# Row sums taken inside the first product, last low halves on VectorE, three gates' tokens ahead of the state in p = 4 steps

**Trace summary.** One profiled execution on the slowest core, in us unless ns is written; L12 is line 12 of the kernel. 1 busy time (PEld: TensorE's weight loads), 2 busy tenths in 40 slices (PEclk: granted clock), 3 DMA queues, 4 the chain that ended last, 5 costly groups with the idle time before them and its releaser, 6 DMA issues.

```text
span 473.3 us, 7640 instructions
## 1 busy us (share of the span) xinstructions
PE 447.9 (95%) x2516; PEld 385.3 (81%) x2516; DVE 377.9 (80%) x926; ACT 354.9 (75%) x730; POOL 112.4 (24%) x164
## 2 busy tenths in 40 slices
...
GB/s 226 296 29 67 25 0 46 89 24 0 24 1 89 91 1 2 0 1 24 134 68 120 14 1 2 0 11 113 82 129 26 1 1 69 67 46 0 1 0 89
DMA packets 29547, 23.78 MB, mean 50 GB/s; under 512 B 2578, under 2 KB 25620, under 8 KB 29252
## 3 DMA queue, kind: packets, MB, share of 16 engines
...
## 4 chain that ended last, share of the span: by engine, by line
PE 78%; DVE 11%; ACT 4%; issue 3%; POOL 1%; DMA 1%; SPq 0%; ACTq 0%; POOLq 0%; DVEq 0%
PE ps L1090 15%; PE ps L1091 14%; PE ps L1092 14%; PE ps L1170 8%; PE ps L1166 7%; PE ps L1167 7%; PE ps L1257 3%; DVE stats L902 2%; ACT gates L623 2%; PE ps L1110 2%; PE ps L1103 2%; PE ps L1277 1%; PE ps L1119 1%; PE ps L1297 1%; DMA res<-adjT 1%
## 5 line engine op out<-in xcount | busy, mean ns | idle before, releaser
L623 ACT ACTIVATE gates<-ps,lbias 128x256 f32<-128x256 f32 (+3 forms) x312 | 161.5, 567 | 25.6 <-PE ps L1170 22.5
L1090 PE MATMUL ps<-h_t,wl_s 128*128 128x256 f32 (+3 forms) x240 | 80.9, 337 | 2.3 <-DVE h_t L967 1.4
L1091 PE MATMUL ps<-h_t,wl_s 128*128 128x256 f32 (+3 forms) x240 | 78.9, 329 | 0.0
L1092 PE MATMUL ps<-h_t,wl_s 128*128 128x256 f32 (+3 forms) x240 | 78.9, 329 | 0.0
L1166 PE MATMUL ps<-rec,wl_s 128*128 128x256 f32 (+3 forms) x192 | 59.1, 314 | 0.9 <-DVE rec L874 0.9
L1167 PE MATMUL ps<-rec,wl_s 128*128 128x256 f32 (+3 forms) x192 | 58.8, 312 | 0.0
L704 ACT ACTIVATE gates<-cell 128x512 f32<-128x512 f32 (+3 forms) x88 | 45.5, 519 | 15.8 <-DVE cell L857 11.8
L1170 PE MATMUL ps<-rec,wl_s 128*128 128x256 f32 (+3 forms) x192 | 52.7, 315 | 1.6 <-DVE rec L895 1.5
L1090 PEld LDWEIGHTS ps<-h_t,wl_s 128*128 128x128 f32 x240 | 45.5, 189 | 8.3 <-DVE h_t L967 2.2
L558 POOL TENSOR_TENSOR xs<-x_in,xs 128x512 fp32r<-128x512 f32 x16 | 24.2, 1512 | 106.4 <-ACT xs L663 106.4
L1092 PEld LDWEIGHTS ps<-h_t,wl_s 128*128 128x128 f32 x240 | 45.4, 189 | 3.2
...
## 6 DMA issues: line engine op xcount, KB each, us to landing
...
```

Of the source, the lines that this page charges most:

```text
L623: act.activation(gates[:, s, g, 0:w], gate_bank(p, t, k, i, g)[:, 0:w], ACT.Tanh if g == GG else ACT.Sigmoid, bias=lbias[:, 0, p - 1, g:g ...
L1090: mm(o, l[HI], r[HI], start=start, stop=False)
L1091: mm(o, l[HI], r[LO], start=False, stop=False)
L1092: return mm(o, l[LO], r[HI], start=False, stop=stop)
```

**Timings so far.**

| what | value |
|---|---|
| time, median of 3 (lowest to highest) | 475.41 us (475.29 to 475.74) |
| the profiled execution: own time, span | 475.14 us, 473.3 us |
| PE busy | 447.9 us, 95% of the span, 2516 matmuls |
| DVE busy | 377.9 us, 80% |
| ACT busy | 354.9 us, 75% |
| POOL busy | 112.4 us, 24% |
| chain that ended last | PE 78%, DVE 11%, ACT 4%, issue 3% |
| granted TensorE clock, mean | 0.994 of full speed |

**Computes.**

```python
h = relu(einsum('ts,bsh->bth', adj, x @ Wg0 + bg0))
h = relu(einsum('ts,bsh->bth', adj, h @ Wg1 + bg1))
for p in range(1, 5):                      # an LSTM over windows of p tokens
    nw = 512 // p
    wins = h[:, :nw * p, :].reshape(16 * nw, p, 128)
    last = lstm_last(Wih[p-1], Whh[p-1], bih[p-1], bhh[p-1], wins)
    h = h.at[:, arange(nw) * p + (p - 1), :].set(last.reshape(16, nw, 128))
x = layernorm(x + h)
# attention over 256 edges (src, dst): softmax of the scores within one src
# (with log adj[src, dst] added), 4 heads, sums to the nodes, then W_out
x = layernorm(x + edge_attention(x, W_lin, a, W_val, W_out, adj, src, dst))
```

**Change tried.** The jobs WP and WS are gone. The row sums are now made in U0: after the three matmuls of each block c of `adj`, two matmuls multiply ones by the high and low half of that block, into the bank of W; U0 signals its end before the last two of them. WARM_START goes from 20 to 17. XL moves from POOL to DVE. In p = 4 steps with a state the token products, and the products with the state's high half, of three gates and not two come before the wait for the low half. All five order lists are new; of these, the ends of PE's and DVE's are shown.

```diff
-    L400@704 N1@3 N2@6 L411@2517 L410@0425 L421@1760 L420@4217 L431@6503 GM0@1247 L430@6053 NP1@6 OX0@0 OX1@5 OX2@3
-    NP0@6 GM1 GM2 GX2 GX1 GX0 GX3 Q0@6 Q1@4 LG@2 SD SC V1@1 OX3@76 V0@4 AB1@1 AB0@2 MW0@4 MW1@1 OE1 O1 OE0 O0 OE2 O2
-    OE3 O3
...
+    L400@173 N2@2 N1@5 L411@6041 L410@7316 L421@2046 L420@3176 L431@5204 L430@1376 NP1@2 GM0@5041 NP0@3 GM1 GM2 GX2
+    GX1 GX0 GX3 Q0@7 Q1@6 LG@2 OX3@34 SD SC V1@0 OX0@5 OX1@1 OX2@7 V0@6 AB1@0 AB0@2 MW0@6 MW1@0 OE1 O1 OE0 O0 OE2 O2
+    OE3 O3
...
-    C431 S431 C430 NP1 S430 TP1 NP0 TP0 AP1 AP0 LP1 LP0 GX1 GX3 Q0 Q1 SCA SCB AB1 AB0 MW0 MW1 VT1 VT0 VT2 VT3 F2 F3
...
+    R421 D421 S420 R420 D420 XL2 C431 XL1 XL0 S431 C430 NP1 S430 TP1 NP0 TP0 AP1 AP0 LP1 LP0 GX1 GX3 Q0 Q1 SCA SCB
+    AB1 AB0 MW0 MW1 VT1 VT0 VT2 VT3 F2 F3
...
-WARM_START = 20
+WARM_START = 17
...
                 sp.wait_ge(S["adj_split"], NC)
-                sp.wait_ge(S["part_sums"], 2)
                 sp.dma_start(const_t, consts[:, C_NROW:C_EALL]).then_inc(S["ld_const"], 16)
...
-                if kind == "WP":
-                    for c in range(2):
-                        pool.wait_ge(S[f"ld_adj{2 * c}"], 16)
-                        pool.wait_ge(S[f"ld_adj{2 * c + 1}"], 16)
-                        pool.tensor_tensor(parts[:, c, :], raw_adj[:, 2 * c, :], raw_adj[:, 2 * c + 1, :], ALU.add)\
-                            .then_inc(S["part_sums"], 1)
-                    pool.wait_ge(S["part_sums"], 2)
-                    pool.tensor_tensor(parts[:, 2, :], parts[:, 0, :], parts[:, 1, :], ALU.add)\
-                        .then_inc(S["part_sums"], 1)
-                elif kind == "X":
+                if kind == "X":
...
-                elif kind == "WS":
-                    act.wait_ge(S["part_sums"], 3)
-                    act.activation(part_s[:, HI, :], parts[:, 2, :], ACT.Copy).then_inc(S["sums_hi"], 1)
...
-                elif kind == "WS":
-                    dve.wait_ge(S["sums_hi"], 1)
-                    TT(part_s[:, LO, :], parts[:, 2, :], part_s[:, HI, :].bitcast(f32), ALU.subtract)\
-                        .then_inc(S["sums_split"], 1)
...
+                elif kind == "XL":
+                    c = int(at)
+                    dve.wait_ge(S["x1_high"], N["x1_high"][at, i])
+                    TT(per_batch(x1_s[:, LO, c, :]), res[:, :, c, :], per_batch(x1_s[:, HI, c, :]).bitcast(f32),
+                       ALU.subtract).then_inc(S["x1_low"], 1)
...
-                ahead = [0, 1]
+                ahead = [0, 1, 2] if p == 4 and t else [0, 1]
...
                 if kind == "W":
-                    pe.wait_ge(S["ones_r"], 2)
-                    pe.wait_ge(S["sums_split"], 1)
-                    for hl in (HI, LO):
-                        mm(bank(job, 0), ones_r, part_s[:, hl, :], start=(hl == HI), stop=(hl == LO))
                     pe.wait_ge(S["ld_b"], 96)
...
-                    m.then_inc(S[full], 1)
+                        if c == NC - 1:
+                            m.then_inc(S[full], 1)
+                        if job == ("U", "0", 0):
+                            for hl in (HI, LO):
+                                mm(bank(("W", "", 0), 0), ones_r, adj_s[:, hl, c, :],
+                                   start=(c == 0 and hl == HI), stop=(c == NC - 1 and hl == LO))
```

More of the change, by code:

```diff
@@ L77 @@
 PE_ORDER = """
[L78 to L92, removed]
@@ L93 @@
-    MW1@0 3: L301@143 2: O0@2 3: L300@567 2: O1@0 O3@1 O2@4 3: L311@3265 L310@7043 L321@2651 L320@7043 L401@625 N0@1
-    L400@704 N1@3 N2@6 L411@2517 L410@0425 L421@1760 L420@4217 L431@6503 GM0@1247 L430@6053 NP1@6 OX0@0 OX1@5 OX2@3
-    NP0@6 GM1 GM2 GX2 GX1 GX0 GX3 Q0@6 Q1@4 LG@2 SD SC V1@1 OX3@76 V0@4 AB1@1 AB0@2 MW0@4 MW1@1 OE1 O1 OE0 O0 OE2 O2
+    U0@0 W@12 U1@3 Z0@4 U2@5 Z1@6 Y0@7 U3@0 Z2@1 Y1@2 H0@3 Z3@4 1: U0@6 0: Y2@5 1: U1@7 Z0@0 0: H1@1 Y3@3 1: U2@6 0:
+    P@2 1: Z1@7 0: H2@4 H3@5 E@01 1: Y0@3 0: L100@624 1: Z2@7 0: L102@526 L101@452 L103@601 1: U3@2 0: L200@645 2:
@@ new lines @@
+    U0@1 1: Y1@0 0: L201@645 1: Z3@2 0: L210@6475 LN@6 1: Y2@0 0: L211@7452 2: Z0@1 0: L301@670 2: U1@4 1: Y3@5 0:
+    L300@270 L311@6473 2: Z1@0 0: L310@2167 L321@4310 2: U3@5 0: L320@6274 L400@103 2: U2@5 0: N2@6 L401@274
+    L410@1306 N0@2 N1@7 L411@4360 L420@1234 L421@6032 L430@1425 L431@6305 1: H3@7 H2@4 0: N3@1 1: H1@2 H0@5 2: Y1@3
+    Y0@0 1: L100@674 L101@125 L102@637 2: Z3@4 1: L200@206 2: Z2@1 Y3@3 3: U1@7 1: L103@450 L201@216 0: GX3@3 GX0@5
+    GX2@0 1: L210@4672 0: GX1@3 1: L211@1654 0: Q0@7 Q1@2 3: Z1@0 1: L301@163 0: SC@5 3: U0@4 U3@7 1: L311@2610 2:
@@ new lines @@
+    Y2@3 1: L300@561 0: AB0@0 V1@2 AB1@6 V0@1 1: L321@7521 L310@6570 0: MW1@2 MW0@1 1: L400@365 L320@4702 0: O0@1 3:
+    Z0@3 0: O1@5 1: L401@647 0: O3@0 O2@2 1: L410@1647 L411@5721 3: U2@4 1: L420@6527 N0@0 L421@1376 N1@5 L430@2031
+    N2@7 L431@6153 2: H2@0 1: N3@2 2: H0@6 H1@1 H3@5 3: Y0@7 Z2@3 2: L100@204 L102@165 L101@270 L103@416 3: Y1@5 2:
+    L200@274 3: Z3@0 1: GX0@6 2: L201@127 1: GX3@4 3: Y3@0 1: GX1@1 GX2@2 2: L210@5674 L211@6573 L301@425 1: Q0@6
+    Q1@1 3: Y2@7 2: L300@324 1: SC@6 2: L311@5123 L310@4156 1: V1@2 V0@0 AB1@5 AB0@4 2: L321@6102 1: MW1@3 MW0@7 2:
@@ new lines @@
+    L320@5461 1: O2@0 2: L401@327 L400@456 1: O1@1 O3@0 O0@3 2: L410@7245 L411@1675 L420@3246 N2@1 L421@5702
+    L430@6314 N1@2 L431@5073 N0@1 3: H1@4 2: N3@6 3: H3@2 H2@5 H0@0 L102@371 L100@642 L101@503 L103@716 L201@425 2:
+    GX1@0 GX3@7 GX2@1 GX0@3 3: L200@624 2: Q1@7 Q0@1 V1@0 V0@3 SC@2 3: L210@6417 L211@5032 2: AB0@6 AB1@4 MW0@7
+    MW1@1 3: L301@035 2: O1@6 3: L300@427 2: O0@1 O3@0 O2@3 3: L311@5624 L310@7136 L321@5240 L320@7136 L401@254 N0@0
+    L400@173 N2@2 N1@5 L411@6041 L410@7316 L421@2046 L420@3176 L431@5204 L430@1376 NP1@2 GM0@5041 NP0@3 GM1 GM2 GX2
@@ L98 @@
 ACT_ORDER = """
[L99 to L128, removed]
@@ L129 @@
-    HP0 GX2 GX0 Q0 Q1 V1 SC V0 MW0 MW1 F1 F0 F3
+    X0 CA0 CA1 CA2 CA3 X1 W U0 X2 X3 U1 Z0 1: X0 0: U2 Z1 Y0 1: X1 0: U3 LW Z2 Y1 H0 1: X2 U0 0: Y2 1: U1 X3 0: Z3
+    H1 1: Z0 0: Y3 1: U2 2: X0 0: H2 1: Z1 0: H3 g100 i100 o100 i102 g102 o102 TC100 TC102 o101 R100 i103 i101 g101
+    o103 TC101 g103 i200 R101 g200 TC103 R102 o200 1: U3 2: U0 X2 0: TC200 i201 g201 R200 R103 TC201 2: X1 1: Z2 Y1
+    0: o201 i210 R201 f210 g210 o210 1: Z3 0: LN TC210 i211 1: Y2 0: R210 g211 f211 o211 g301 o301 TC211 i301 1: Y0
@@ new lines @@
+    0: R211 TC301 2: U1 0: R301 g300 o300 i300 2: Z0 0: TC300 i311 f311 R300 g311 o311 1: Y3 0: TC311 g310 2: Z1 0:
+    R311 f310 i310 o310 2: X3 0: i321 TC310 f321 R310 o321 g321 TC321 2: U3 0: R321 i320 g320 f320 o320 i400 o400
+    g400 TC320 TC400 R320 3: X0 0: i401 g401 o401 TC401 g410 o410 f410 i410 2: U2 3: X1 0: TC410 g411 i411 f411 o411
+    TC411 f420 g420 i420 o420 o421 TC420 i421 f421 g421 o430 TC421 g430 i430 f430 o431 g431 f431 TC430 A0 i431 1: H3
+    0: TC431 A2 1: H2 0: A1 1: H1 H0 0: A3 2: Y1 1: i100 g100 o100 TC100 g101 2: Y0 1: R100 i102 i101 g102 o102 2:
@@ new lines @@
+    Z3 1: TC102 TC101 o101 R102 g200 i200 2: Z2 Y3 1: o200 TC200 g103 R200 o103 R101 i103 3: U1 1: o201 i201 0: GX3
+    1: TC103 g201 0: GX0 1: TC201 g210 R103 i210 R201 f210 o210 0: GX2 GX1 1: TC210 i211 g211 R210 f211 o211 0: Q0
+    Q1 1: TC211 g301 i301 TC301 3: Z1 X3 1: R211 o301 R301 0: SC 3: U3 X2 1: g311 f311 o311 i311 3: U0 1: g300 o300
+    TC311 i300 R311 TC300 0: V1 V0 1: g321 i321 R300 f321 o321 2: Y2 1: TC321 i310 g310 f310 R321 o310 0: MW1 1:
+    TC310 0: MW0 1: R310 i400 o400 g400 TC400 i320 g320 f320 o320 TC320 R320 i401 g401 o401 TC401 0: F0 1: o410 i410
@@ new lines @@
+    f410 g410 0: F1 1: i411 f411 g411 TC410 o411 3: Z0 0: F2 1: TC411 o420 i420 g420 f420 0: F3 1: TC420 g421 i421
+    f421 o421 o430 TC421 f430 g430 i430 A0 i431 g431 f431 o431 TC430 TC431 A1 2: H2 3: U2 1: A2 A3 2: H1 H0 H3 3: Y0
+    2: i100 g100 o100 i102 TC100 g102 o102 R100 i101 g101 TC102 i103 o101 TC101 R102 o103 g103 R101 i200 g200 o200
+    TC103 TC200 3: Z3 2: i201 3: Y1 2: g201 1: GX0 2: R200 o201 R103 TC201 1: GX3 2: R201 g210 i210 f210 1: GX2 3:
+    Z2 2: o210 TC210 1: GX1 2: R210 g211 i211 f211 o211 TC211 g301 i301 R211 1: Q0 Q1 2: o301 TC301 g300 i300 R301
@@ new lines @@
+    o300 TC300 3: Y3 2: R300 g311 i311 f311 1: SC 2: f310 i310 o310 3: Y2 2: TC311 g310 1: V0 V1 2: o311 R311 i321
+    g321 f321 TC310 1: MW1 2: R310 TC321 o321 1: MW0 2: R321 g320 i320 f320 o320 TC320 i401 o401 g401 i400 g400 R320
+    TC400 o400 TC401 1: F2 2: i410 o410 g410 f410 TC410 g411 i411 o411 f411 1: F1 2: TC411 1: F0 2: g420 o420 i420
+    f420 o421 i421 f421 TC420 g421 1: F3 2: g430 TC421 f430 o430 i430 A2 i431 g431 o431 f431 TC430 TC431 A1 3: H1 H3
+    2: A0 A3 3: H2 H0 i102 g102 o102 i100 TC102 g100 o100 i101 TC100 g101 R102 i103 TC101 g103 R100 o101 o103 g201
@@ new lines @@
+    i201 2: GX3 GX2 GX0 GX1 3: R101 TC103 g200 i200 2: Q1 Q0 3: o200 TC200 TC201 o201 R200 R201 2: V1 3: R103 2: V0
+    SC 3: i210 g210 o210 f210 g211 f211 i211 TC210 o211 R210 2: MW0 3: TC211 2: MW1 3: R211 i301 g301 o301 TC301
```

(63 more changed lines are left out.)

11 lines of the change are left out of this document (3 added, 8 removed).

**Effect.** Run time went up by 1.0%.

The changed kernel takes 480.44 us (median of 4 runs, 479.86 to 481.63); the kernel before took 475.53 us beside it. The ratio is 1.0101, 95% interval 1.0083 to 1.0118: it is slower by 4.9 us. The profiled execution took 480.41 us, its span is 478.2 us.

A forecast was written before the change was run, and what follows sets the result against it. PE was taken to bound the kernel, busy for 447.9 of 473.3 us. The terms 2.5 + 1.0 + 0.4 - 0.5 summed to 3.4 us gained, giving 472.0 us, with a range of 469.8 to 474.6 us.

The forecast's parts named there:

- The start gains 2.5 us: Start of the kernel: faster splits of `adj` and fewer warming matmuls let U1 begin at about 13.3 us, not 15.87.
- The gain is carried on, since PE has almost no idle time behind it: Behind the start: PE has almost no idle time for 100 us, so the 2.5 us gained should be carried on.
- The new order may open waits elsewhere: 0.5 us, together with XL: Loss of 0.5 us: XL adds three 0.69 us operations to busy VectorE, and the new order may open waits.
- The third gate ahead gains 0.4 us: Near the end: it fills part of PE's 1.02 us wait for the state's low half, gaining 0.4 us.
- GM0 and OX out of the way of L430, the last LSTM step: 1.0 us: At the end: moving GM0 (2.0 us) and OX (1.64 us) lets L430 end 2 us earlier; 1.0 us taken.
- XL ahead of S431, which makes a last state, as the way to no gain: Last rounds: start's gain turns into waits, XL delays last state 1 us; time stays 475.6 us (within 0.2%: chance 0.09).

**Why the prediction was wrong.**

The prediction was 472.0 us, 3.4 us faster; the kernel became 4.9 us slower. The main cause is the order of the gates in ScalarE's new list: in 16 of the 24 p = 4 steps with a state, the gate o, whose sum PE makes last and which the new cell does not need, stands ahead of i, g or f. ScalarE takes its list in order and stands idle for it, the state comes later, and PE waits for the state. With o put behind i, g and f in these steps, and nothing else touched, the changed kernel took 474.32 us instead of 480.44; and the reverse, this order in 12 steps of a kernel of 473.8 us (the kernel before with the row sums inside the first product), made it 487.24 us. Where o also stands ahead of the tanh of the other part's cell (6 of the 16 steps), it holds that up too. The rest of the change shows no gain beside the row sums: 474.32 us with everything but the early o against 473.8 us with the row sums alone.

- *The start gains 2.5 us.* Right. U1 began at 13.49 us, where 13.3 was forecast. Beside the sums on GpSimd the last two splits of `adj` on VectorE took 3.22 us; without them all four took 2.73 us, 0.68 us each. The first split before, 0.69 us, was called one without a neighbour on GpSimd; by the trace it began at 7.22 us and the first sum at 7.36 us, so not every split that overlaps a sum is slowed. The Trainium skill says in "SBUF — State Buffer", section "Who interferes with whom", that a VectorE instruction with two SBUF inputs contends with a GpSimd instruction that reads SBUF; the trace agrees for the last two splits (1.6 us each beside the sums, 0.68 us without).
- *The gain is carried on, since PE has almost no idle time behind it.* Right of the row sums, wrong of the change. With the row sums inside the first product alone the kernel took 473.8 us, ratio 0.9959, and PE kept a lead of 2.4 to 2.7 us to the end. In the changed kernel the lead of 2.4 us was down to 0.1 us at 94 us. That part is not the gates: the kernel with o put back lost it as well. Its trace names a wait of 0.7 us for a split of U and one of 0.9 us for a state's high half there; where the rest went, and which choices of the new lists bring the waits, was not tried.
- *The new order may open waits elsewhere: 0.5 us, together with XL.* This is the step that failed. The new lists alone, on the code of before and with the split XL on VectorE, took 487.93 us, 12.5 us more than the kernel before. The gates' order explains 6.1 us in the changed kernel: by the times at which PE ends its jobs, about 1.2 us in the p = 4 steps of each of the first three rounds and 2.3 us in the last. I read the lists of PE and VectorE at their ends and never ScalarE's, whose changed lines were in the diff. The profile also had the price at hand: ScalarE's waits for the end of a gate's sum were already 22.5 us before, the largest row of its waits; they rose to 27.9 us, and with o put back they are 18.2 us. The Trainium skill says in "PSUM — Partial Sum Buffer", section "Engine vs sequencer instructions", that the queue of ScalarE is strictly first in, first out; the trace agrees: in step 410 of round 1 of the changed kernel ScalarE stood idle for 1.16 us, the last 0.75 us of it with the sums of i, g and f ready and only that of o missing.
- *The third gate ahead gains 0.4 us.* Alone it gained nothing: 475.89 us, ratio 1.0007. The wait for the state's low half fell from 1.5 to 0.8 us; that the gates i and g come out of PE later, behind the products of the third gate, is the likely reason why nothing is left of it, but it is argued. With the new lists the third gate ahead is worth more: with two gates ahead the changed kernel took 484.94 us, 4.5 us more, of which about 0.7 us go with PE's clock. There ScalarE waits for o, and with three gates ahead PE has less left to do for o once the state's low half is there; this reading is argued, the 4.5 us are measured.
- *GM0 and OX out of the way of L430, the last LSTM step: 1.0 us.* It fits. GM0 stood behind L431; between the end of L431 and the end of the last output product PE makes up 0.9 us on the kernel before, both in the changed kernel (6.70 us behind, then 5.76) and with o put back (0.83 us behind, then 0.09 ahead). No run had this move alone, and other jobs of the lists moved in this stretch too.
- *XL ahead of S431, which makes a last state, as the way to no gain.* Not borne out. In the changed kernel the three XL operations on VectorE ended at 438.80 us, when the tanh that S431 needs was done as well (438.39 us and 0.41 us long), and S431 began at 438.83 us. PE's longest wait, 1.98 us, was earlier, for a state that VectorE made behind the statistics of a layernorm and the cell of the other part; with o put back 1.27 us of it is left. What XL on VectorE is worth by itself was not tried.

None of the loss is TensorE's clock: in the profiled execution of the changed kernel it is granted in full, 2.4 GHz, from 5.9 to 473.5 us.
